# Counting stage of a graph kernel: steps of one unit of 128 edges, four one-hot pairs addressed by the step modulo four

## What was changed

A step is one unit (`EU` is 1), and the one-hot pairs are a ring of four (`HR`). The number of steps `RT` goes from 260 + 160 = 420 steps of three pairs to 781 + 160 = 941 steps of one pair. VectorE, whose loop is unrolled, has the ring's slot as a constant; TensorE works it out in its run-time loop. The rows `key_r` and `lo_r` come from the setup in two pieces of up to 512 steps.

```diff
-EU = 3
+EU = 1
+HR = 4
 UNITS = -(-E // (EU * P))
 RT = E // (EU * P) + NW
 RC = -(-RT // P)
...
-        hot_lo = sb("hot_lo", [P, EU, P], BF16, wins)
-        hot_key = sb("hot_key", [P, EU, CW], BF16, wins)
+        hot_lo = sb("hot_lo", [P, HR, P], BF16, wins)
+        hot_key = sb("hot_key", [P, HR, CW], BF16, wins)
...
-                        mm = pe.transpose(bank[((3, 4, 2), (0, 1, 7))[k][q]][:, c * P:c * P + n],
+                        mm = pe.transpose(bank[((3, 4), (0, 1))[k][c // 4]][:, c % 4 * P:c % 4 * P + n],
                                           er[0:n, k, c, q * P:(q + 1) * P].bitcast(F32), identf[0:n, 0:n])
...
                     with pe.Fori(iters[b], iters[b + 1]) as r:
-                        for q in range(EU):
-                            pe.wait_ge(hot_ready, EU * r + q + 1)
-                            pe.matmul(bank[b % 4][:, 0:CW], hot_lo[:, q, :], hot_key[:, q, :], start=False, stop=False).then_inc(hot_used, 1)
+                        slot = r % HR
+                        pe.wait_ge(hot_ready, r + 1)
+                        pe.matmul(bank[b % 4][:, 0:CW], hot_lo[:, bass.ds(slot, 1), :].rearrange("p a n -> p (a n)"),
+                                  hot_key[:, bass.ds(slot, 1), :].rearrange("p a n -> p (a n)"), start=False, stop=False).then_inc(hot_used, 1)
...
-            for q in range(EU):
-                link(dve.tensor_copy(key_r[:, q, :], bank[(0, 1, 7)[q]][:, 0:RT]))
-                link(dve.tensor_copy(lo_r[:, q, :], bank[(3, 4, 2)[q]][:, 0:RT]))
+            for h, n in enumerate((512, RT - 512)):
+                link(dve.tensor_copy(key_r[:, 0, h * 512:h * 512 + n], bank[h][:, 0:n]))
+                link(dve.tensor_copy(lo_r[:, 0, h * 512:h * 512 + n], bank[3 + h][:, 0:n]))
...
             for r in range(RT):
-                for q in range(EU):
-                    ge(dve, hot_used, EU * (r - 1) + q + 1)
-                    dve.tensor_scalar(hot_lo[:, q, :], iota_lo[:, :], lo_s[:, q, r:r + 1], None, ALU.is_equal)
-                    dve.tensor_scalar(hot_key[:, q, :], iota_key[:, :], key_s[:, q, r:r + 1], None,
-                                      ALU.is_equal).then_inc(hot_ready, 1)
+                ge(dve, hot_used, r - HR + 1)
+                dve.tensor_scalar(hot_lo[:, r % HR, :], iota_lo[:, :], lo_s[:, 0, r:r + 1], None, ALU.is_equal)
+                dve.tensor_scalar(hot_key[:, r % HR, :], iota_key[:, :], key_s[:, 0, r:r + 1], None,
+                                  ALU.is_equal).then_inc(hot_ready, 1)
```

## What the kernel has to compute

```
x = layernorm(x + attention_layer(x, edge_attr_16, ..., src, dst))
def gin_conv(x, src, dst, eps, wa, ba, wb, bb, n):
    agg = segment_sum(x[src], dst, num_segments=n)
    h = (1.0 + eps) * x + agg
    return relu(h @ wa + ba) @ wb + bb
h = relu(gin_conv(x, src, dst, ...first weights))
h = gin_conv(h, src, dst, ...second weights)
return layernorm(x + log_softmax(h))
```

## Baseline

| | |
|---|---|
| time, median of 3 runs | 3044.73 us (3043.59 to 3046.52) |
| span of the profiled execution | 3034.3 us |
| counting stage, VectorE's first to last instruction | 2262.4 to 2870.4 us |
| VectorE busy in 2262 to 2871 us | 533.78 of 609 us |
| TensorE busy in 2262 to 2871 us | 511.58 of 609 us |
| TensorE's granted clock there | 0.93 |

### Profiler output for the unedited kernel

The page is one execution under the profiler, slowest core; times in us unless marked ns, Lnnn a source line. Parts: engine busy times, 40 slices in busy tenths (PEclk is TensorE's granted clock), DMA queues, the critical chain, the costliest instruction groups (busy, mean ns, idle before and its releaser), DMA issues.

```text
span 3034.3 us, 33003 instructions
## 1 busy us (share of the span) xinstructions
PE 1998.5 (66%) x6500; PEld 797.8 (26%) x6501; DVE 2397.0 (79%) x4773; ACT 757.7 (25%) x1167; POOL 1190.3 (39%) x1017
## 2 busy tenths in 40 slices
PE   0000578888888878886668820466629888787797
PEld 0000233333333333332223310122202222222243
DVE  3531799999999999996669969988889998787800
ACT  2211233333333333332223300233300111121212
POOL 4827677777777777765545400000000000000000
PEclk9999999999999999997889965799969999899878
DMA  3334233333333333321211110466500000000000
GB/s 126 136 111 151 46 64 62 63 72 63 63 62 63 70 59 67 63 61 42 48 44 61 58 68 0 132 184 187 182 24 4 1 1 0 0 0 0 0 1 3
DMA packets 198157, 185.25 MB, mean 61 GB/s; under 512 B 142595, under 2 KB 155730, under 8 KB 196939
## 3 DMA queue, kind: packets, MB, share of 16 engines
q1 hardware_dynamic: 156454, 110.06, 13.4%
q0 software_dynamic: 36816, 41.66, 7.4%
q10 hardware_dynamic: 4832, 33.00, 2.7%
HBM read 107.19 MB, written 78.14 MB: 61 GB/s over the span
## 4 chain that ended last, share of the span: by engine, by line
POOL 26%; PE 23%; issue 20%; DVE 13%; DMA 12%; SPq 4%; DVEq 1%; ACT 1%; POOLq 0%; ACTq 0%
POOL h_stage L532 21%; PE quad L789 12%; DMA md<-group_sums 4%; PE quad L827 3%; DMA edge_rows<-h_stage 3%; SPq L370 3%; POOL blk_f L578 2%; DMA h_stage<-in_x,src_ring 2%; DVE mt L1312 2%; PE bank L757 2%; DVE hot_key L1410 2%; DVE em L1240 2%; PE bank L690 1%; PE quad L785 1%; DVE hot_lo L1409 1%
## 5 line engine op out<-in xcount | busy, mean ns | idle before, releaser
L532 POOL DMA_INDIRECT h_stage<-in_x,src_ring x784 | 900.7, 1149 | 260.7 <-issue 234.7
L690 PE MATMUL bank<-em,identf 128*128 128x512 f32 x1776 | 914.5, 619 | 90.1 <-ACT spb L933 88.1
L1240 DVE TENSOR_TENSOR em<-quad,blk_f 128x1024 f32<-128x1024 f32 x444 | 525.2, 1212 | 142.9 <-PE quad L680 96.1
L789 PE MATMUL quad<-hot_key,hot_lo 128*128 128x500 bf16 x1260 | 459.8, 399 | 31.2 <-DVE hot_key L1410 1.3
L1410 DVE TENSOR_SCALAR hot_key<-iota_key,key_s 128x500 bf16<-128x500 f16 x1260 | 428.8, 340 | 0.0
L690 PEld LDWEIGHTS bank<-em,identf 128*128 128x128 f32 x1776 | 320.3, 195 | 348.5 <-issue 248.3
L1409 DVE TENSOR_SCALAR hot_lo<-iota_lo,lo_s 128x128 bf16<-128x128 f16 x1260 | 307.3, 244 | 74.8 <-PE quad L789 74.1
L680 PE MATMUL quad<-wst,eft 100*128 100x512 bf16 x888 | 267.7, 406 | 35.2 <-DVE em L1240 35.1
L922 ACT ACTIVATE em<-em 128x1024 f32<-128x1024 f32 x222 | 231.3, 1055 | 151.4 <-DVE em L1285 144.6
L1248 DVE TENSOR_TENSOR em<-em 128x1024 f32<-128x1024 f32 x222 | 269.0, 1212 | 0.0
L1285 DVE TENSOR_TENSOR em<-em,spb 128x1024 f32<-128x1024 f32 x222 | 260.5, 1211 | 0.0
(11 more groups left out here) (265 smaller groups left out, 1806.1 us busy)
## 6 DMA issues: line engine op xcount, KB each, us to landing
md<-group_sums SPq DMA_DIRECT2D x136, 384.0 KB, 3.0
group_sums<-spb SPq DMA_DIRECT2D x111, 384.0 KB
edge_rows<-rows_f ACTq DMA_DIRECT2D x8, 3222.7 KB
h_stage<-in_x,src_ring POOLq DMA_INDIRECT x784, 2.5
ef_in<-in_edge_attr ACTq DMA_DIRECT2D x8, 781.2 KB
edge_rows<-h_stage SPq DMA_DIRECT2D x97, 64.0 KB, 4.1
fence<-fence_d SPq DMA_DIRECT2D x1, 3840.2 KB, 11.2
blk_f<-edge_rows,est_i POOLq DMA_INDIRECT x97, 3.5
```

Of the source, the lines that this page charges most:

```text
L532: pool.indirect_dma_start(h_stage[:, k, j, :], None, x, bass.IndirectOffsetOnAxis(ap=src_ring[:, c % 2, n % HCH, j:j + 1], axis=0)).then_i ...
L690: mm = pe.matmul(bank[5][:, :], identf[:, :], em[:, b, j, :, :, :].rearrange("p i a o -> p (i a o)"), start=(j == 0), stop=(j == G - 1))
L789: pe.matmul(bank[b % 4][:, 0:CW], hot_lo[:, q, :], hot_key[:, q, :], start=False, stop=False).then_inc(hot_used, 1)
L1240: dve.tensor_tensor(em[:, b, 2 * q:2 * q + 2, :, :, :].rearrange("p j i a o -> p j i (a o)"), quad[:, 2 * q % 4:2 * q % 4 + 2, :].rearrang ...
```

## Forecast, written ahead of the run

VectorE bound the old counting stage; TensorE's steps would slow the new one: 583 us of steps, 35 of window changes and 57 of loads make 675, 65 more; the setup saves 13, giving 3097 us, range 2895 to 3190.

## On the chip

Change in run time: +6.5%.

The changed kernel takes 3243.36 us (median of 4 runs, 3229.39 to 3251.59) against 3044.16 us (median of 4 runs): a ratio of 1.0654 with a 95% interval of 1.0627 to 1.0681. It is slower by 199 us. The profiled execution, which was the fastest of the four, has a span of 3227.6 us, 193 us more than before.

The account below looks back on a forecast made before the run.

Parts of the forecast that it names:

- TensorE, not VectorE, sets the pace of the new loop: Counting stage: TensorE's step of about 0.62 us, not VectorE's 0.425 us, sets the pace; stage about 675 us, 65 us more.
- A loop end takes 0.46 us and was hidden in the loop of three pairs: TensorE's counting loop: the loop end takes about 0.46 us, hidden by two quick pairs; now every pair goes through it.
- The addresses add five instructions at 35 ns, 0.16 us in all: TensorE's counting loop: modulo and two computed addresses add five instructions at some 35 ns, estimated from 0.14 us for about four.
- a step of 0.62 us: Counting stage: loop end plus five instructions make a step about 0.62 us; 941 steps take 583 us.
- the stage before was put at 610 us: Counting stage before the change: 1260 pairs at 0.425 us plus 75 us of VectorE idle time, 610 us.
- The rest of the stage: Counting stage beside its steps: 160 window changes add about 0.2 us each, 35 us; nine loop-bound loads keep some 57 us.
- 13 us less in the setup, with 16 gathers in place of 24: Setup: 24 gathers of 128 rows become 16; about a third of the 27.33 us wait and some VectorE work go.
- The strongest way to the other side, 2897 us: Counting stage: loop end and addresses fit under 0.425 us, VectorE keeps the pace; chance of faster by over 0.2%: 0.36.

Follow-up runs that it names:

- the four experiments' kernels: Changed kernel with fixed operands (2969.01 us), bitwise and for modulo (3197.88), operands from a wide zero tile (3089.15), or fixed operands without hot_key (2969.37).

## Afterwards

### Why the prediction was right in direction and too small

The forecast was 3097 us, and 3190 us at the most; the kernel took 3243 us. The main cause: TensorE has to work out its two operands' addresses in each step of a run-time loop, and its instruction stream then needs 0.748 us for a pair that VectorE makes in 0.425 us. With fixed operands (a constant tile of zeros) in place of the computed ones, everything else kept, a step takes 0.486 us, the counting stage 547 in place of 795 us, and the kernel is 2.15% faster than the one before in place of 6.54% slower. The addresses cost (0.748 - 0.486) x 941 = 247 us.

- **TensorE, not VectorE, sets the pace of the new loop: right.** VectorE's idle time ahead of its first matrix rose from 75 to 321 us. In the kernel with fixed operands, leaving out the longer of VectorE's two operations as well changed nothing: 2969.37 in place of 2969.01 us.
- **A loop end takes 0.46 us and was hidden in the loop of three pairs: right, nearly.** Alone, without addresses, it measured 0.486 us a step, of which 208 ns is the branch. It is above VectorE's 0.425 us by itself, so that even free addresses would have left a part of the gain behind: with fixed operands the stage was 55 us shorter than before, not 135.
- **The addresses add five instructions at 35 ns, 0.16 us in all: the step that failed.** They added 0.262 us. The rate came from two products that followed one another 0.14 us apart, divided by a guessed four instructions, and the guess of five more had no row behind it. Nor does the sum come out: 0.46 us and five times 35 ns are 0.635 us and not 0.62. The trace shows two more instructions in the loop, a packet of register operations at 100 ns and a single one at 36 ns; beside their own durations the step grew by another 0.12 us. With a single packet at 46 ns (operands taken from a wide tile of zeros at the column of the step) a step grew by 0.11 us, again some 0.06 us more than the record (0.597 - 0.486 us, of which 46 ns are the packet and 6 ns the loop's own packet). So the instructions were fewer than guessed and each cost about 0.13 us in place of 0.035.
- **What that makes of the time.** In the sum, a step of 0.62 us became 0.748 us, which is 941 x 0.128 = 120 us of the 146 us that were missing: 96 us by the addresses and 24 us by the loop end. The rest is 13 us that the setup did not give, 8 us because the stage before was put at 610 us and measured 602, and 6 us between the profiled execution, the fastest, and the median.
- **The rest of the stage: right.** 941 steps at their measured length leave 91 us of the changed kernel's 795, and 90 us of the 547 with fixed operands; 160 window changes at 0.2 us (35 us) and nine loads of loop bounds (57 us) had been put at 92 us.
- **13 us less in the setup, with 16 gathers in place of 24: 3 to 4 us came, and they don't show in the total.** The gathers that went were no longer waited for, but the chain then waited as long for others: it left the gather waits at 309.8 us (283.94 + 25.90) and before at 310.9 us (283.59 + 27.33). The edge stage's first product on VectorE began at 334.9 in place of 339.0 us, and at 334.8 to 336.1 us in the four experiments' kernels, which have the same gathers. The counting stage began at 2273.8 in place of 2268.2 us, but in those four at 2257.6 to 2266.4 us: from execution to execution its start moves by more than what the setup saves.
- **The strongest way to the other side, 2897 us, needed loop end and addresses under 0.425 us.** Together they take 0.748 us.

The counting stage adds up as follows. 319 pairs fewer saved 319 x 0.425 = 136 us. A step that grew from 0.425 to 0.748 us cost 941 x 0.323 = 304 us: 57 us by the loop end's 0.486 us and 247 us by the addresses. What is left of the stage beside the steps, the loads of loop bounds and the window changes above all, grew from 602 - 1260 x 0.425 = 67 to 91 us; a reason that fits, but was not tested, is that before the pairs behind a window change were ready and caught up, one 0.14 us after the other. The sum is 304 - 136 + 24 = 192 us, and the stage measured 193 us more.

TensorE's clock isn't the cause, though it fell. The windows view of the changed kernel (busy us and count of PE, PEld, DVE, ACT and POOL, then the granted clock, the DMA share and GB/s):

```profile
2262.00:2300.00 38.00, 20.38 (x36) 3.75 (x36) 23.72 (x86) 0.23 (x1) 1.19 (x2) 0.50 0.01 1
2500.00:2600.00 100.00, 73.12 (x155) 15.88 (x154) 60.65 (x241) 9.98 (x17) 0.00 (x0) 0.60 0.00 0
```

The same view of the kernel before, for the first stretch:

```profile
2262.00:2300.00 38.00, 29.34 (x78) 7.54 (x78) 32.11 (x152) 1.07 (x2) 0.00 (x0) 0.87 0.02 7
```

In the first stretch, which TensorE enters after 55 us without work, the changed kernel is granted 0.50 (the 1.2 GHz level): the product's records are 0.57 to 0.58 us long and a step is 0.748 us. TensorE's timeline of the changed kernel has stretches with the shorter records of the higher level (2.4 GHz) and the same step, such as this one, 0.73 to 0.77 us from start to start:

```profile
2503.61 0.37 PE L790 MATMUL quad<-hot_key,hot_lo 128*128 x1 [0.36 <-DVE hot_key L1411]
2504.38 0.37 PE L790 MATMUL quad<-hot_key,hot_lo 128*128 x1 [0.40 <-issue]
2505.11 0.37 PE L790 MATMUL quad<-hot_key,hot_lo 128*128 x1 [0.36 <-issue]
2505.85 0.48 PE L790 MATMUL quad<-hot_key,hot_lo 128*128 x1 [0.36 <-issue]
```

Of the 781 steps that follow another within a window, 264 ran at the higher level from start to end and 449 at the lower; both took 0.748 us in the mean.

### What to carry to other kernels

A change that takes products away from one engine has to be priced on the instruction stream of the other as well: when a run-time loop does one short operation a turn, as here, its branch and its address arithmetic can set the pace. Ask the trace for the loop's own line before guessing, since its branch and register instructions have records there, and leave room for the time between them, in this loop some 0.06 us for each further instruction. The ring's slot was a constant in VectorE's unrolled loop and needed no instruction there; the same slot in TensorE's run-time loop cost 0.26 us a pair, and taking three pairs a turn with constant slots was worth more here than sparing 319 superfluous pairs.

### What the runs showed of the hardware

- TensorE's compare-and-branch took 208 to 215 ns (median) in all these loops, 67 ns at the least. In each trace exactly 160 of them, as many as there are windows, took less than 100 ns and all others 200 ns or more; so the short ones are probably those that leave the loop. The Trainium skill, in "Advanced Engine Details and Errata", section "Control Flow Timing", gives about 108 ns; the traces here don't agree for a turn of the loop, and the measured number decides.
- Each further instruction of TensorE's stream cost some 0.06 us beyond its record, be it a single operation or a packet. Beyond the sum of its records a step was longer than with fixed operands by 0.059 us with one more instruction and by 0.124 us with two (0.748 - 0.417 = 0.331 against 0.486 - 0.279 = 0.207; with an and in place of the modulo 0.125). If each instruction costs the same, nothing is left over that a matmul with register operands would cost by itself.
- With a pair each 0.75 us, the granted clock was 0.69 in the stage (2268 to 3070 us), against 0.93 with a pair each 0.425 us (2262 to 2871 us), and the steps did not lengthen for it: 0.748 us in the mean at either level.
- VectorE's copy of the key rows from f16 to f32 took 1046 ns for 128 x 941, and before only 832 ns for 128 x 1260. The reason was not tried.
